# A scan's carry written into column 0 by ScalarE, the read-out in four lumps, and SyncE's issues in another order

## The edit

The addition on VectorE goes. Once per chunk a small product (12 rows) gives the inputs of token 0 of all channels, ScalarE copies them to `u0`; GpSimd adds the carry to its part of them, and ScalarE writes the sum into column 0 of the group's inputs, behind the next group's exponential. The read-out of a chunk goes from seven steps of two or three columns of tokens to four of four, in every other group. SyncE stores the parts of both halves with one issue instead of two, loads the epilogue's data and the weights later, and stores the 5 MB of zeros in four pieces in chunks 4 to 7 instead of at once in chunk 1.

```diff
-PARTS_ST, X_ST, X_LAST, SPILL = 16 * (NP * DH + 3), 16 * 2 * NP, 16 * 2, 16
+PARTS_ST, X_ST, X_LAST, SPILL = 16 * (NP + 3), 16 * 2 * NP, 16 * 2, 16
...
-                                for dh in range(DH):
-                                    sp.q.dma_start(s["parts_d"][m, dh, :, t5_of(blk)], dt_parts[blk % 2][:, j, dh, :]
-                                                   ).then_inc(st, 16)
+                                sp.q.dma_start(s["parts_d"][m, :, :, t5_of(blk)].rearrange("h p t -> p h t"),
+                                               dt_parts[blk % 2][:, j, :, :]).then_inc(st, 16)
...
+ZEROS = 4
 CT = P // T
-Y_STEPS = ((0, 1), (2, 3), (4, 5), (6, 7), (8, 9), (10, 11, 12), (13, 14, 15))
-TILE_END = ((0, "y_out"), (1, "yT"), (2, "yt"), (3, "proj"), (4, "proj2"), (6, "resid"))
+Y_STEPS = ((0, 1, 2, 3), (), (4, 5, 6, 7), (), (8, 9, 10, 11), (), (12, 13, 14, 15))
+TILE_END = ((0, "y_out"), (2, "yT"), (3, "yt"), (4, "proj"), (4, "proj2"), (6, "resid"))
...
+            hand_on = j == 0 and c % CPB
+            if hand_on:
+                while open_z:
+                    yield from advance()
+                yield stamp("first", c)
             yield ("stream", gi)
+            if hand_on:
+                yield stamp("first_out", c)
...
-        if gi == GROUPS + 1:
-            yield ("zero_slots",)
+        if gi == GROUPS + 2:
+            yield from (("load_epilogue", 0), ("load_weights",))
+        if gi == 2 * GROUPS + 2:
+            yield ("load_epilogue", 1)
+        if j == GROUPS // 2 and 4 <= c < 4 + ZEROS:
+            yield ("zero_slots", c - 4)
...
+        u0 = sb("u0", [P, 2, P + 32])
...
+        n_carried = lambda gi: gi + 1 - GROUPS * (gi // (GROUPS * CPB) + 1)
...
-            load_epilogue(0)
-            load_epilogue(1)
-            for tile, name, done in weights:
-                sp.q.dma_start(tile[:, :, :], a[name]).then_inc(sem(done), 16)
...
+                elif kind == "first":
+                    c, z = x
+                    n = NP * DH
+                    pe.wait_ge(sem(f"rows_ld{c % 2}"), ROWS_LD * (c // 2 + 1))
+                    pe.wait_ge(sem("z_free"), z)
+                    pe.q.matmul(bank_z[:, 384:512], bstat[0:n, c % 2, 0, :], xdiag[0:n, c % 2, 0, 0, :, 0], start=True, stop=True
+                                ).then_inc(sem("first"), 1)
...
+                if gi:
+                    hand_on(gi - 1)
+
+            def hand_on(gi):
+
+                if gi // GROUPS % CPB:
+                    act.wait_ge(sem("inputs"), gi + 1)
+                    act.wait_ge(sem("carry_made"), 2 * n_carried(gi))
+                    act.q.copy(per_d(bank_in[gi % 2])[:, :, 0], carry[:, gi % NB, :]).then_inc(sem("handed_on"), 1)
...
+                elif kind == "first_out":
+                    c, z = x
+                    firsts.up()
+                    act.wait_ge(firsts.sem, firsts.n)
+                    if c >= 2:
+                        act.wait_ge(sem("carry_made"), 2 * n_carried(GROUPS * (c - 1) - 1))
+                    act.q.copy(u0[:, c % 2, 0:P], bank_z[:, 384:512]).then_inc(sem("z_free"), 1)
...
-                    first = per_d(bank_in[gi % 2])[:, :, 0]
-                    done(dve.q.tensor_tensor(first, first, carry[:, gi % NB, :], ALU.add))
-                    settle()
+                    dve.wait_ge(sem("handed_on"), n_carried(gi))
...
+                        n, whole = n_carried(gi), carry[:, gi % NB, :]
+                        half, ch = divmod(G * j, P // 2)
                         pool.wait_ge(sem("scan"), gi - GROUPS + 1)
-                        half, ch = divmod(G * j, P // 2)
-                        pool.q.tensor_tensor(carry[:, gi % NB, :], first, h[:, half_slot(c - 1, half), ch:ch + G, T - 1],
-                                             ALU.mult).then_inc(sem("carry_made"), 1)
-                        n_carries += 1
-                        pool.wait_ge(sem("carry_made"), n_carries)
+                        if n > NB:
+                            pool.wait_ge(sem("handed_on"), n - NB)
+                        pool.q.tensor_tensor(whole, first, h[:, half_slot(c - 1, half), ch:ch + G, T - 1], ALU.mult
+                                             ).then_inc(sem("carry_made"), 1)
+                        pool.wait_ge(sem("z_free"), u0_at[c])
+                        pool.wait_ge(sem("carry_made"), 2 * n - 1)
+                        d = 64 * half + 8 * (j % 4)
+                        own = u0[:, c % 2, d:d + 64].rearrange("p (h i) -> p h i", h=2)[:, :, 0:8]
+                        pool.q.tensor_tensor(whole.rearrange("p (h i) -> p h i", h=2), whole.rearrange("p (h i) -> p h i", h=2), own,
+                                             ALU.add).then_inc(sem("carry_made"), 1)
+                        pool.wait_ge(sem("carry_made"), 2 * n)
```

More of the change, by code:

```diff
@@ L652, in router_steps @@
         yield [("scatter", i, j) for j in range(2)]
-Z_WRITE = {"tr": "xt", "mm": "logit", "rank": "place", "yT": "yt", "proj": "resid"}
+Z_WRITE = {"tr": "xt", "mm": "logit", "rank": "place", "yT": "yt", "proj": "resid", "first": "first_out"}
 Z_DONE = {v: x for x, v in Z_WRITE.items()}
@@ L710, in scan_schedule @@
         c_read -= 1
-        if 0 <= c_read < CHUNKS and step < len(Y_STEPS):
+        if 0 <= c_read < CHUNKS and step < len(Y_STEPS) and Y_STEPS[step]:
             yield ("y", c_read, Y_STEPS[step])
@@ L762, in selective_scan @@
         x1_at = {c: z + 1 for kind, *x in schedule if kind == "resid" for c, z in (x,)}
+        u0_at = {c: z + 1 for kind, *x in schedule if kind == "first_out" for c, z in (x,)}
+        n_carried = lambda gi: gi + 1 - GROUPS * (gi // (GROUPS * CPB) + 1)
         half_slot = lambda c, half: (2 * c + half) % HS
@@ L802, in on_sp @@
                     load_epilogue(x[0])
+                elif kind == "load_weights":
+                    for tile, name, done in weights:
+                        sp.q.dma_start(tile[:, :, :], a[name]).then_inc(sem(done), 16)
                 elif kind == "zero_slots":
+                    n, rows = x[0], SLOTS // ZEROS
                     sp.wait_ge(sem("zeroed"), 1)
-                    sp.q.dma_start(s["disp_d"][0:SLOTS, :].rearrange("(p r) d -> p r d", p=P),
-                                   s["zero"][:, :].unsqueeze(1).broadcast_to([P, SLOTS // P, D])).then_inc(sem("zeros"), 16)
-                    sp.q.dma_start(s["eout_d"][SLOTS:SLOTS + 1, :], s["zero"][0:1, :]).then_inc(sem("zeros"), 16)
+                    sp.q.dma_start(s["disp_d"][rows * n:rows * (n + 1), :].rearrange("(p r) d -> p r d", p=P),
+                                   s["zero"][:, :].unsqueeze(1).broadcast_to([P, rows // P, D])).then_inc(sem("zeros"), 16)
+                    if n == 0:
+                        sp.q.dma_start(s["eout_d"][SLOTS:SLOTS + 1, :], s["zero"][0:1, :]).then_inc(sem("zeros"), 16)
                 elif kind == "load_experts":
@@ L942, in place_c @@
                 ins.then_inc(sem("c_placed"), 1)
-            sds, exps, tiles = Tally(sem("r_mom")), Tally(sem("r_sub")), Tally(sem("r_xT"))
+            sds, exps, tiles, firsts = Tally(sem("r_mom")), Tally(sem("r_sub")), Tally(sem("r_xT")), Tally(sem("first"))
             for kind, *x in schedule:
@@ L947, in on_act @@
                     stream(*x)
+                elif kind == "scan":
+                    if x[0] == TOTAL - LAG:
+                        hand_on(TOTAL - 1)
+                elif kind == "first_out":
[5 more added lines that the diff above has]
+                    act.q.copy(u0[:, c % 2, 0:P], bank_z[:, 384:512]).then_inc(sem("z_free"), 1)
                 elif kind == "y":
@@ L1045, in on_dve @@
                 if kind in ("y", "y_out", "yT", "yt", "proj", "load_parts", "load_epilogue", "load_experts",
-                            "zero_slots", "proj2"):
+                            "load_weights", "zero_slots", "proj2", "first",
+                            "first_out"):
                     continue
@@ L1170, in on_pool @@
             pool.q.memset(before[:, :], 0.0)
-            n_carries = 0
             for kind, *x in schedule:
@@ L1191, in on_pool @@
                     first, t = ROUTED[blk][0], ROUTED[blk][0] + i
-                    pool.wait_ge(sem("zeros"), 32)
+                    pool.wait_ge(sem("zeros"), 16 * (ZEROS + 1))
                     pool.wait_ge(sem("r_slot"), 2 * blk + 2)
```

## What the kernel has to compute

```python
delta, B_ssm, C_ssm = jnp.split(xn @ x_proj_w.T, [R, R + N], axis=-1)      # N = 64 states
delta = jax.nn.softplus(delta @ dt_proj_w.T + dt_proj_b)
A = -jnp.exp(A_log)
C_used = C_ssm[:, jnp.arange(L) % 64, :]
def step(h, inp):
    dt, b, xt, c = inp
    dA = jnp.exp(dt[:, :, None] * A)
    h = dA * h + dt[:, :, None] * b[:, None, :] * xt[:, :, None]
    return h, jnp.einsum('bdn,bn->bd', h, c)
_, ys = jax.lax.scan(step, h0, xs)
x = x + (y + x * D_param) @ out_proj_w.T
...
x = x + moe(layernorm(x))            # top 2 of 8, capacity 1.25
x = x + linear_attention(layernorm(x))
x = x + gated_mlp(layernorm(x))
```

## The kernel as it stood

| what | before |
|---|---|
| time, median of 3 | 1439.84 us |
| profiled execution | 1432.26 us, span 1431.0 us |
| TensorE busy | 1227.9 us (86%) |
| VectorE busy | 903.4 us (63%) |
| ScalarE, GpSimd busy | 459.6, 236.9 us |
| scan (L1017), 256 times | 584.5 us busy, 19.7 us idle before |
| addition of the carry (L1013), 240 times | 40.3 us busy, 26.0 us idle before, 15.0 of it for L844's products |
| decay exponential (L930), 512 times | 278.7 us busy |
| read-out (L858), input products (L844), decay products (L826) | 268.7, 210.1, 128.2 us busy |

### One profiled run, no edit

One profiled execution on the slowest core, in us unless ns is written; L12 is line 12 of the kernel. 1 busy time (PEld: TensorE's weight loads), 2 busy tenths in 40 slices (PEclk: granted clock), 3 DMA queues, 4 the chain that ended last, 5 costly groups with the idle time before them and its releaser, 6 DMA issues. The chain is left out here.

```text
span 1431.0 us, 34444 instructions
## 1 busy us (share of the span) xinstructions
PE 1227.9 (86%) x14818; PEld 859.2 (60%) x14818; DVE 903.4 (63%) x1340; ACT 459.6 (32%) x900; POOL 236.9 (17%) x667
## 2 busy tenths in 40 slices
PE   3746999989999999989987399999999357899998
PEld 2535666666666666666655277777777123456665
DVE  5867999999998999989986411111111448752211
ACT  3863444454444543444433111111111100111210
POOL 9541111111113111131121200000000650000000
PEclk9865778778777796877766599999999689999999
DMA  3897422112212221231213252222220310000000
GB/s 99 281 290 206 116 52 52 46 39 52 53 44 60 52 52 38 47 82 30 44 51 134 69 205 96 96 96 96 96 96 19 97 40 0 1 0 15 15 15 15
DMA packets 162426, 106.86 MB, mean 75 GB/s; under 512 B 91401, under 2 KB 152970, under 8 KB 159970
## 3 DMA queue, kind: packets, MB, share of 16 engines
q1 hardware_dynamic: 154226, 83.29, 19.8%
q0 software_dynamic: 7616, 20.78, 4.5%
q10 hardware_dynamic: 432, 0.59, 0.1%
HBM read 63.07 MB, written 41.52 MB: 73 GB/s over the span
## 5 line engine op out<-in xcount | busy, mean ns | idle before, releaser
L1017 DVE TENSOR_TENSOR_SCAN h<-decay,psum 128x1024 f32<-128x1024 f32 x256 | 584.5, 2285 | 19.7 <-POOL decay L1188 6.5
L930 ACT ACTIVATE decay<-psum 128x512 f32<-128x512 f32 x512 | 278.7, 597 | 329.7 <-PE psum L826 250.3
L858 PE MATMUL psum<-h,cstat 128*32 128x128 f32 x4096 | 268.7, 398 | 1.5 <-issue 1.2
L844 PE MATMUL psum<-xdiag,bstat 96*128 96x64 bf16 x4096 | 210.1, 215 | 28.6 <-DVE h L1017 26.6
L844 PEld LDWEIGHTS psum<-xdiag,bstat 96*128 96x128 bf16 x4096 | 175.0, 112 | 52.0 <-DVE h L1017 35.6
L826 PEld LDWEIGHTS psum<-rows,shared 32*128 32x128 bf16 x4096 | 92.2, 105 | 133.0 <-issue 83.9
L826 PE MATMUL psum<-rows,shared 32*128 32x64 bf16 x4096 | 128.2, 209 | 42.5 <-ACT decay L930 21.5
L858 PEld LDWEIGHTS psum<-h,cstat 128*32 128x32 f32 x4096 | 134.5, 134 | 49.3 <-issue 5.8
L1184 POOL TENSOR_TENSOR carry<-decay,h 128x16 f32<-128x16 f32 x240 | 57.9, 241 | 507.5 <-ACT decay L930 506.6
L1264 PE MATMUL psum<-xdt,shared 128*128 128x320 f32 x512 | 140.7, 436 | 0.7 <-ACT xdt L1319 0.7
L1276 PE MATMUL psum<-shared,hid 128*128 128x256 f32 x640 | 139.5, 379 | 0.6 <-ACT hid L1317 0.6
(11 more groups left out here) (181 smaller groups left out, 1018.1 us busy)
## 6 DMA issues: line engine op xcount, KB each, us to landing
shared<-in_w SPq DMA_DIRECT2D x16, 1024.0 KB, 8.8
xdiag<-x_parts_d SPq DMA_DIRECT2D x256, 48.0 KB
x_parts_d<-x_parts POOLq DMA_DIRECT2D x46, 256.0 KB, 6.4
parts_d<-dt_parts SPq DMA_DIRECT2D x48, 128.0 KB, 4.5
rows<-parts_d SPq DMA_DIRECT2D x128, 48.0 KB
disp_d<-zero SPq DMA_DIRECT2D x1, 5120.0 KB
xd<-disp_d SPq DMA_DIRECT2D x8, 640.0 KB, 5.7
eout_d<-eo SPq DMA_DIRECT2D x8, 640.0 KB, 4.0
```

The source lines that it names most:

```text
L844: ins = pe.q.matmul(to.rearrange("p d (s e) -> p s d e", e=2), bstat[0:ROWS, c % 2, b, :], xdiag[0:ROWS, c % 2, b, :, d, :], start=True, s ...
L858: ins = pe.q.matmul(bank_y[32 * q:32 * q + 32, P * (c % CT):P * (c % CT + 1)].rearrange("p (s d) -> p s d", s=2), s["cstat"][:, tok, :], h ...
L930: act.q.activation(decay[:, gi % NB, 8 * half:8 * half + 8, :], per_d(bank_a[half]), ACT.Exp).then_inc(sem("exp"), 1)
L1017: dve.q.tensor_tensor_scan(out=h[:, half_slot(c, half), ch:ch + G, :].rearrange("p d t -> p (d t)"), data0=decay[:, gi % NB, :, :].rearran ...
```

## Measured

New time over old: 0.972, so faster.

The changed kernel takes 1401.69 us (median of 10 runs, 1395.97 to 1403.67) where the kernel before takes 1441.55 us (10 runs beside it): ratio 0.972, interval 0.970 to 0.974, 40 us less. All of that lies in the stretch of the scans.

The account below looks back on a forecast made before the run. The prediction took VectorE's scan to bound about 98 to 752 us, TensorE close behind. It took off 30 us (60% of 240 groups at 0.21 us) and about 5 us for earlier row loads: 1406 us, range 1388 to 1430.

Parts of the forecast that it names:

- VectorE sets the pace, and the addition costs 0.21 us per group, 50 us in all: In the scan stretch: VectorE's scan bounds; the addition with its wait costs 0.21 us, 240 times, at most 50 us.
- Only the 60% of groups at the higher clock get it: 30 us: In the scan stretch: 0.21 us comes off 60% of 240 groups, where TensorE's clock is high; 30 us.
- The four lumps gain nothing at the lower clock, and have no term in the sum: TensorE's read-out at the lower level: nearly the same time in four lumps, about 2.45 us a group, so no gain.
- Rows ahead of zeros and weights: about 5 us: Early chunks: loading rows before the 5 MB of zeros and the weights cuts VectorE's idle time by about 5 us.
- The work moved to ScalarE and GpSimd fits beside the scan: Each group: one short copy on ScalarE and 0.24 us more on GpSimd fit beside VectorE's scan.
- The way to a slower end: lumps keep TensorE at the lower clock, 1460 us: TensorE's ring with lumps: 2.6 us a group instead of 2.5, about 1460 us; chance of slower 0.10.

## Looking back

### Why the prediction was right, and which step of it was not

The forecast was 1406 us, within 1388 to 1430; the changed kernel takes 1401.69 us where before it took 1441.55. The main cause is the one that was forecast: the small addition in front of each scan left VectorE, which bounds that stretch (637 of 679 us busy before). With the addition put back on VectorE, and all else of the change kept, the kernel takes 1429.26 us: 28 of the 40 us. Less work and a higher clock on TensorE, from the read-out in four lumps instead of seven steps, and shorter waits for rows, from SyncE's order, make up the rest.

- **VectorE sets the pace, and the addition costs 0.21 us per group, 50 us in all.** Right as a price and as an upper bound. Scans in a row step by 2.19 us, with the addition by 2.40; in the changed kernel 15 scans in a row take 32.94 us.
- **Only the 60% of groups at the higher clock get it: 30 us.** The size came near (28 us, with the change's other parts in place), but by luck: the split by the clock did not hold. The 60% was rounded up from a mean clock of 0.78 between 250 and 400 us; over the whole scan stretch the kernel before had 0.75, half of the time at either level. And groups at the lower level got the gain too. Between two scans whose second has a carry, 2.40 us is the pace with the addition and 2.20 without. Counted in the profiled execution of the changed kernel, 78 of the 130 such steps wholly at the higher level took at most 2.30 us, and 27 of the 42 wholly at the lower one, about the same share. Only with the read-out in seven steps did the level count: 68 of 107 against 41 of 91 with the rest of the change kept (counts of one execution each). With the carry's new way alone, read-out and SyncE's order as before, the kernel takes 1425.19 us, so the addition's removal by itself brought 17 us.
- **The four lumps gain nothing at the lower clock, and have no term in the sum.** This is the step that failed. The kernel before with the lumps alone gained 7 us (1435.09), and taking them out of the changed kernel cost 17 (1419.19). They go with less busy time on TensorE in two ways. A start of the read-out has a price: at the lower level 16 of its instructions take 1.08 us and 32 take 1.95, so by this estimate three starts fewer in each of 32 chunks are 20 us, which is what the read-out's busy time fell by (268.7 to 248.4). And the mean granted clock of the scan stretch rose from 0.75 to 0.80 with the lumps alone; in the changed kernel, at 0.82, the same number of input and decay products took 314 us instead of 338. The prediction saw 0.06 us a group of the first effect (2.51 against 2.45 us) and booked it as nothing; the clock itself it took as fixed.
- **Rows ahead of zeros and weights: about 5 us.** Right: 7 us with SyncE's order alone (1435.16), and TensorE's early waits for rows fell from 10.8 to 3.5 us.
- **The work moved to ScalarE and GpSimd fits beside the scan.** Nearly right: VectorE's idle time in the scan stretch rose only from 42 to 50 us. But the scans of the changed kernel show 29.9 us of waits for ScalarE's copy. By an estimate from the trace, for about 15 us of them the copy had carry and input products and stood behind the exponentials; 8 us are input products that came late from TensorE, 7 us the carry. A place between the two exponentials was no cure: the kernel with the carry's new way alone was no faster with it (1425.35 us), and the whole change was 39 us slower (1441.15), as the second exponential, which the next decay products need, then waits behind the copy for the input products. A place ahead of both exponentials was not tried.
- **The way to a slower end: lumps keep TensorE at the lower clock, 1460 us.** The clock went the other way, from a mean of 0.75 to 0.82.

The parts alone give 17, 7 and 7 us, 31 together, and the change 40. Most of the 9 us between can lie in the meeting of lumps and hand-on, as the lumps are worth 17 us in the changed kernel (14 by the ratios) and 7 alone; the three intervals together leave some 6 us of doubt, and SyncE's order was not taken out of the changed kernel. How much of the lumps' worth is the fewer starts and how much the clock was not separated, as no run held the clock.

### What to carry to other kernels

When an engine that is 94% busy loses work, look first at the one that is 90% busy: in this kernel the removal alone brought 17 of 50 us, and a second, cheap relief of the next engine, the read-out in lumps, was worth 17 us (14 by the ratios) beside it and 7 without it. Group instructions that pay for each start. When a small operation moves to an engine in a ring of waits (decay products, exponential, next decay products), put it behind what the ring needs next, even if its own result then comes later: here the other order cost 39 us.

### What was not expected of the hardware

Less work for TensorE was no relief. With the carry's new way alone and 7 of 16 read-out columns left out, TensorE's instructions in 677 us fell from 12,376 to 10,715, but its busy time only from 624 to 605 us: the mean granted clock went from 0.72 to 0.59, and its 4,096 input products took 244 us where they had taken 216 us. The Trainium skill, "TensorE: Matmul & The Clock Gate", section "What's actually happening", says that the gate is set by how busy TensorE has been recently, and that the throttled state is the default. The trace bears this out only in part, as the recorded busy time does not order these stretches: 605 of 677 us went with 0.59, and 570 of 678 us, with the lumps alone, with 0.80. That fewer, longer lumps raise the clock, from 0.75 to 0.80, is seen here but was not taken apart.

The read-out's own instructions hardly follow the clock: 32 of them took 1.92 us among input products of 0.64 us (the higher level) and 1.95 us among those of 1.03 us (the lower). A higher clock gave back time on the decay and input products. Timeline of TensorE at the lower level, in the kernel before and then in the changed kernel:

```profile
276.02 1.03 PE L844 MATMUL psum<-xdiag,bstat 96*128 96x64 bf16 x16
276.98 1.08 PE L858 MATMUL psum<-h,cstat 128*32 128x128 f32 x16
```

```profile
413.32 1.03 PE L859 MATMUL psum<-xdiag,bstat 96*128 96x64 bf16 x16
414.28 1.95 PE L873 MATMUL psum<-h,cstat 128*32 128x128 f32 x32
```

A scan over 1024 elements steps by 2.19 us, a plain product of 1024 elements on VectorE by 1.14 us (start to start, in the preparation). The Trainium skill, "DVE: opcode table, instruction layouts, handler registers and perf-mode slots", section 6 ("Datapath and trigger behaviour"), says that the built-in scan runs at half throughput; the trace agrees, with 1.92 times the product's time.
